# First stage rebuilt by chunks on a transposed x, in a gated cross-attention and mixture-of-experts kernel

## The edit

A second copy of x is given to the kernel transposed, so x needs no first normalisation and no first transpose: Wv has its column means taken out on the chip (`weight_means`, `centre_weights`), and the values of a chunk come from raw transposed x. The layernorm's factor cancels in the cosine; the bias is multiplied by the deviation instead. The row of deviations and the row of inverse text norms of a chunk go out to memory and come back broadcast over the partitions (`broadcast_scales`, on GpSimd's queue). The text side is done chunk by chunk, four ahead. Adding the product to x moves from GpSimd to VectorE (`attend`), the second normalisation from VectorE to ScalarE (`normalise2`). The loads are issued chunk by chunk, some from ScalarE's queue; the shared weights are split in the pieces of `PIECES`; the five experts that were loaded during the first stage are loaded after it, with the others. The second transposes and the router of a chunk are in the next chunk's round, after `values`. The second and third stage are the same.

```diff
+        CTX = ring(4, [2, CW])
+        XT = ring(3, [KD, CW])
+        TT = ring(5, [CW])
+        SQT = ring(2, [CW])
+        BC = ring(3, [2, CW])
+        VT = ring(2, [CW])
...
-        CUT_ORDER = [(e - 1, raw_slot(e)) for e in range(CTX_FROM, E)] + [(E - 1, STAGE[:, 0, :])]
-        EARLY = len(CUT_ORDER) - 1
-        CUT_ORDER += [(e - 1, raw_slot(e)) for e in range(UNDER + 1, CTX_FROM - 1)] + [(CTX_FROM - 2, STAGE[:, 1, :])]
+        CUT_ORDER = [(e - 1, raw_slot(e)) for e in range(UNDER + 1, E)] + [(E - 1, STAGE[:, 0, :])]
         LATE = len(CUT_ORDER)
-        CUT_ORDER += [(e - 1, raw_slot(e)) for e in range(1, UNDER)] + [(UNDER - 1, STAGE[:, 0, :])]
+        CUT_ORDER += [(e - 1, raw_slot(e)) for e in range(1, UNDER)] + [(UNDER - 1, STAGE[:, 1, :])]
...
-        NSMALL = 5 * 16
         WP = WSH // NC
...
+            def load_ctx(c):
+                sp.dma_start(CTX[c % 4][0:KT], ctx_k[:, :, c * CW:(c + 1) * CW]).then_inc(ld_ctx[c % 4], 16)
+            def load_xt(c):
+                sp.dma_start(XT[c % 3], xt_k[:, :, c * CW:(c + 1) * CW]).then_inc(ld_xt[c % 3], 16)
+            def load_x(c):
+                sp.dma_start(X[:, of(c), :], x_tiles[:, of(c), :]).then_inc(ld_x[c], 16)
+            load_ctx(0)
+            sp.dma_start(gates_in[:, 0:1], g_xattn.partition_broadcast(P)).then_inc(ld_gates, 16)
+            sp.dma_start(gates_in[:, 1:2], g_ffn.partition_broadcast(P)).then_inc(ld_gates, 16)
+            sp.dma_start(bvc[:, :], bv.rearrange("(p o) -> p o", o=1)).then_inc(ld_gates, 16)
+            load_x(0)
+            sp.dma_start(wv[:, :, :], wv_t.rearrange("(k p) h -> p k h", p=P)).then_inc(ld_wv, 16)
+            load_ctx(1)
+            load_xt(0)
+            load_x(1)
+            sp.wait_ge(t_mm, 1)
+            load_ctx(2)
+            load_x(2)
+            load_xt(1)
+            sp.dma_start(rw[:, :, :], router_w.rearrange("(k p) e -> p k e", p=P)).then_inc(ld_rw, 16)
+            sp.wait_ge(t_mm, 2)
+            load_ctx(3)
...
+                sp.wait_ge(v_mm, i + 1)
+                load_x(4 + i)
+                load_shared(i)
+            load_x(7)
             sp.wait_ge(c_ready, 1)
...
-                             xtd[u * P:(u + 1) * P, :]).then_inc(ld_xtc[u], 16)
-            with sp.Fori(3, NC) as c:
-                store_chunk(c)
+                sp.dma_start(xtd[c * P:(c + 1) * P, :], XHL.rearrange("p a k n -> p (a k n)")).then_inc(st_xt, 16)
+                if c == 3:
+                    sp.wait_ge(st_xt, 4 * 16)
+                    for u in range(2):
+                        sp.dma_start(XTC[:, u, :, :, :].rearrange("p a k n -> p (a k n)"),
+                                     xtd[u * P:(u + 1) * P, :]).then_inc(ld_xtc[u], 16)
             sp.wait_ge(st_rows, NC * 16)
             sp.wait_ge(st_xt, NC * 16)
-            sp.wait_ge(added, 2 * NC)
             sp.wait_ge(r_mm, NC)
-            for m in range(EARLY, LATE):
...
-            def diagonal(c, first=False):
-                if first:
-                    pool.wait_ge(rt_ready, 1)
-                else:
-                    pool.wait_ge(rb, c)
-                pool.tensor_tensor(DG, ident[:, :].unsqueeze(1).to_broadcast([P, TPC, P]),
-                                   rt[:, ds(c * TPC, TPC)].unsqueeze(2).to_broadcast([P, TPC, P]),
...
-            def add_attention(c):
-                for u in range(2):
-                    pool.wait_ge(cos_done, c * 2 + (u + 1))
-                    xs = X[:, ds(c * TPC + 2 * u, 2), :]
-                    pool.tensor_tensor(xs, xs, M[:, 2 * u:2 * u + 2, :], ALU.add).then_inc(added, 1)
...
+            def broadcast_scales(c):
+                pool.wait_ge(sct, c + 1)
+                pool.dma_start(scales[c:c + 1, :].rearrange("o (r q) -> (o r) q", q=P), SCT[:, c % 2, :])\
+                    .then_inc(st_sc, 16)
+                pool.wait_ge(st_sc, (c + 1) * 16)
+                if c >= 3:
+                    pool.wait_ge(cos_done, (c - 2) * 2)
+                pool.dma_start(BC[c % 3].rearrange("p a n -> p (a n)"), scales[c, :].partition_broadcast(P))\
+                    .then_inc(ld_bc[c % 3], 16)
+            for c in range(3):
+                broadcast_scales(c)
+            for c in range(NC):
+                cut(c)
+                if c + 3 < NC:
+                    broadcast_scales(c + 3)
             for n in range(POOL_FROM, POOL_TO):
                 pool.wait_ge(s_ghi, n + 1)
...
+            def value_squares(c):
+                act.wait_ge(vt, c + 1)
+                if c >= 1:
                     act.wait_ge(n_mm, c)
-                act.activation(SQV, bank[5][:, :], ACT.Square, bias=bvc[:, :]).then_inc(v_sqr, 1)
...
+            def normalise2(c):
+                act.wait_ge(nmr_ready, c + 1)
+                if c >= 1:
+                    act.wait_ge(t2, c * 2)
+                    act.wait_ge(st_rows, c * 16)
+                for k in range(TPC):
+                    t = c * TPC + k
+                    last = act.activation(XL2[:, k, :], X[:, t, :], ACT.Identity, bias=nmr[:, t:t + 1],
+                                          scale=rs2[:, t:t + 1])
+                last.then_inc(xl2, 1)
...
+            for c in range(NC):
+                for n in PIECES[c]:
+                    act.wait_ge(ld_shared[(n + 1) * WP // (KD * SH) if n < 7 else 2], 16)
+                    weights_hi(n)
+                if c + 2 < NC:
+                    scale_rows(c + 2)
+                if c + 3 < NC:
+                    text_norms(c + 3)
+                    deviation1(c + 3)
+                if c >= 1:
+                    lag(c - 1, 0)
+                if c + 1 < NC:
+                    value_squares(c + 1)
+                if c >= 1:
+                    lag(c - 1, 1)
+                deviation2(c)
+                if c + 1 < NC:
+                    value_norms(c + 1)
+                if c + 4 < NC:
+                    text(c + 4)
+                normalise2(c)
...
+            def statistics1(c):
+                dve.wait_ge(ld_x[c], 16)
+                for t in range(c * TPC, (c + 1) * TPC):
+                    last = dve.bn_stats(st1[:, t, :], X[:, t, :])
+                in_turn(last)
+                for t in range(c * TPC, (c + 1) * TPC):
+                    last = dve.bn_aggr(mv1[:, t, :], st1[:, t, :])
+                last.then_inc(ag1, 1)
+            def centre_weights():
+                dve.wait_ge(mean_mm, 1)
+                for k in range(KD):
+                    last = dve.scalar_tensor_tensor(out=wv[:, k, :], in0=bank[5][:, 0:H], scalar=-1.0 / D,
+                                                    in1=wv[:, k, :], op0=ALU.mult, op1=ALU.add)
+                last.then_inc(wv_ready, 1)
+            def text_scales(c):
+                dve.wait_ge(sd1_ready, c + 1)
+                dve.reciprocal(rstd1[:, of(c)], SC[:, c, TPC:2 * TPC])
+                dve.wait_ge(t_sqrt, c + 1)
+                in_turn(dve.scalar_tensor_tensor(out=tn[:, of(c)], in0=tn[:, of(c)], scalar=TINY, in1=tn[:, of(c)],
+                                                 op0=ALU.max, op1=ALU.max))
+                dve.reciprocal(SC[:, c, 0:TPC], tn[:, of(c)]).then_inc(rt_ready, 1)
+            def biased_values(c):
+                dve.wait_ge(v_mm, c + 1)
+                dve.wait_ge(ld_bc[c % 3], (c // 3 + 1) * 16)
+                if c >= 2:
+                    dve.wait_ge(dot, (c - 1) * 2)
+                    dve.wait_ge(v_sqr, c - 1)
+                dve.scalar_tensor_tensor(out=VT[c % 2], in0=BC[c % 3][:, 1, :], scalar=bvc[:, :], in1=bank[5][:, :],
+                                         op0=ALU.mult, op1=ALU.add).then_inc(vt, 1)
...
+                in_turn(dve.scalar_tensor_tensor(out=vn[:, of(c)], in0=vn[:, of(c)], scalar=TINY, in1=vn[:, of(c)],
+                                                 op0=ALU.max, op1=ALU.max))
+                in_turn(dve.reciprocal(rv[:, of(c)], vn[:, of(c)]))
+                dve.scalar_tensor_tensor(out=rvt[:, of(c)], in0=rv[:, of(c)], scalar=tg[:, 0:1], in1=ones[:, 0:TPC],
+                                         op0=ALU.mult, op1=ALU.mult)
+                in_turn(dve.scalar_tensor_tensor(out=cap[:, of(c)], in0=vn[:, of(c)], scalar=INV_EPS,
+                                                 in1=rstd1[:, of(c)], op0=ALU.mult, op1=ALU.mult))
...
             def attend(c):
                 for u in range(2):
                     dve.wait_ge(dot, c * 2 + (u + 1))
-                    dve.wait_ge(m_ready, c * 2 + (u + 1))
+                    if c >= 1 and u == 0:
+                        dve.wait_ge(added, c * 2)
                     for i in range(2):
-                        last = dve.scalar_tensor_tensor(out=M[:, 2 * u + i, :], in0=M[:, 2 * u + i, :], scalar=INV_EPS,
-                                                        in1=bank[u][:, i * D:(i + 1) * D],
+                        t = c * TPC + 2 * u + i
```

(180 more changed lines are left out.)

394 lines of the change are left out of this document (135 added, 259 removed).

## The program it belongs to

```python
# xattn: v from the layer-normed x, t from the context, cosine of every v with every t of the batch
v = layernorm(x) @ Wv.T + bv            # 256 -> 128
t = ctx @ Wt.T + bt                     # 192 -> 128
dots = einsum('bih,bjh->bij', v, t)     # 256 x 256 for each batch, as wide as x
x = x + tanh(g_xattn) * dots / maximum(|v_i| * |t_j|, 1e-8)
# ffn on the layer-normed x
h = layernorm(x)
shared = (silu(h @ sw1) * (h @ sw2)) @ sw3               # 256 -> 1024 -> 256
scores = sigmoid(h @ router_w)                           # 16 experts
top2 = top_k(scores + expert_bias, 2)
routed = sum over the 2 chosen experts of swiglu(h) * score   # 256 -> 256 -> 256
x = x + tanh(g_ffn) * (shared + routed)
```

## Baseline

| | |
|---|---|
| median of 3 runs | 590.83 us (590.64 to 592.37) |
| the profiled execution | 594.96 us, span 593.2 us, granted TensorE clock 0.965 on average |
| TensorE busy | 559.5 us (94%) |
| VectorE busy | 387.7 us (65%) |
| ScalarE busy | 250.7 us (42%) |
| GpSimd busy | 275.5 us (46%) |
| chain that ended last, by engine | TensorE 74%, VectorE 14%, GpSimd 3%, ScalarE 3% |

### Profiler output for the unedited kernel

One profiled execution on the slowest core, in us unless ns is written; L12 is line 12 of the kernel. 1 busy time (PEld: TensorE's weight loads), 2 busy tenths in 40 slices (PEclk: granted clock), 3 DMA queues, 4 the chain that ended last, 5 costly groups with the idle time before them and its releaser, 6 DMA issues.

```text
span 593.2 us, 11185 instructions
## 1 busy us (share of the span) xinstructions
PE 559.5 (94%) x3334; PEld 363.4 (61%) x3334; DVE 387.7 (65%) x878; ACT 250.7 (42%) x546; POOL 275.5 (46%) x269
## 2 busy tenths in 40 slices
PE   4998987899999999999899999999999999999997
PEld 2576675776455556665566666666666655555554
DVE  1556989876888676766666556665566536667765
ACT  2355744566224555545433344333443332323322
POOL 1003654343526777876444333443344035776770
PEclk9688979789999999999999999999999999999999
DMA  8977314123924110002233333333344223374442
GB/s 213 259 266 255 108 71 177 71 106 110 329 77 141 58 53 10 28 0 63 78 115 107 108 114 116 111 109 109 114 110 111 68 62 107 90 230 121 129 144 70
DMA packets 52384, 69.97 MB, mean 118 GB/s; under 512 B 8256, under 2 KB 44416, under 8 KB 52336
## 3 DMA queue, kind: packets, MB, share of 16 engines
q1 hardware_dynamic: 42816, 48.41, 25.5%
q0 software_dynamic: 8944, 18.83, 11.7%
q10 hardware_dynamic: 576, 2.10, 1.1%
HBM read 46.30 MB, written 23.01 MB: 117 GB/s over the span
## 4 chain that ended last, share of the span: by engine, by line
PE 74%; DVE 14%; issue 4%; POOL 3%; ACT 3%; DMA 2%; SPq 1%; DVEq 0%; ACTq 0%; POOLq 0%
PE bank L1351 22%; PE bank L1433 17%; PE bank L1372 12%; PE bank L1453 9%; PE bank L1442 3%; PE bank L1422 3%; PE bank L1209 3%; POOL X L476 2%; DMA WR<-in_ctx_t 2%; DVE WR L810 2%; PE bank L1198 1%; DVE st L838 1%; DVE X L1026 1%; DVE G L1048 1%; DVE WS L865 1%
## 5 line engine op out<-in xcount | busy, mean ns | idle before, releaser
L1351 PE MATMUL bank<-XTC,WS 128*128 128x512 f16 x768 | 176.2, 379 | 0.0
L529 POOL DMA_INDIRECT ROWS<-xrow,idx x79 | 76.0, 962 | 108.7 <-PE bank L1422 103.6
L1351 PEld LDWEIGHTS bank<-XTC,WS 128*128 128x128 f16 x768 | 75.2, 98 | 76.9
L1433 PE MATMUL bank<-WR,XTB 128*128 x474 | 115.2, 379 | 0.6 <-issue 0.6
L1372 PE MATMUL bank<-WS,GS 128*128 128x256 f16 x768 | 94.4, 273 | 7.9 <-DVE GS L1054 4.6
L1372 PEld LDWEIGHTS bank<-WS,GS 128*128 128x128 f16 x768 | 73.2, 98 | 34.3 <-DVE GS L1054 12.0
L546 POOL DMA_INDIRECT ROWS<-yrow,posi x64 | 65.5, 1023 | 53.7 <-DMA yrow<-ROWS 23.1
L512 POOL DMA_INDIRECT slot_token<-tokid,sloti x64 | 72.4, 1132 | 23.6 <-issue 19.2
L1124 DVE SCALAR_TENSOR_TENSOR G<-bank,SIL 128x256 f32<-128x256 f32 x79 | 33.5, 425 | 75.4 <-ACT SIL L734 75.3
L734 ACT ACTIVATE SIL<-bank 128x256 f32<-128x256 f32 x79 | 30.3, 383 | 113.8 <-PE bank L1433 113.8
L1048 DVE SCALAR_TENSOR_TENSOR G<-bank,SIL 128x512 f32<-128x512 f32 x63 | 43.5, 690 | 52.4 <-ACT SIL L678 52.0
(11 more groups left out here) (143 smaller groups left out, 710.7 us busy)
## 6 DMA issues: line engine op xcount, KB each, us to landing
yrow<-ROWS SPq DMA_DIRECT2D x79, 128.0 KB, 1.9
WR<-in_routed_w SPq DMA_DIRECT2D x39, 256.0 KB, 5.6
X<-in_x SPq DMA_DIRECT2D x4, 1024.0 KB, 15.9
xrow<-STAGE SPq DMA_DIRECT2D x8, 512.0 KB, 2.9
xtd<-STAGE SPq DMA_DIRECT2D x8, 512.0 KB, 2.6
out<-X SPq DMA_DIRECT2D x7, 512.0 KB, 3.2
WR<-in_ctx_t SPq DMA_DIRECT2D x4, 768.0 KB, 14.0
WR<-in_shared_w SPq DMA_DIRECT2D x3, 1024.0 KB, 15.6
```

Of the source, the lines that this page charges most:

```text
L529: pool.indirect_dma_start(out=XG[:, u, :], out_offset=None, in_=xrow, in_offset=bass.IndirectOffsetOnAxis(ap=idx[:, b:b + 1].bitcast(U32), ...
L1351: last = pe.matmul(acc[:, :], WS[:, wx, at:at + P], XTC[:, u, xx, k, :], start=(k == 0 and m == 0), stop=(k == KD - 1 and m == 2))
L1433: last = pe.matmul(bank[u][:, :], XTB[:, u, xx, k, :], w, start=(k == 0 and m == 0), stop=(k == KD - 1 and m == 2))
```

## Forecast, written ahead of the run

VectorE was taken to bound the first-stage rounds: first attend at 29 us, seven rounds of 11.2 us, last dots 19.5 us earlier; less 2 us for expert loads, 590.8 - 17.5 = 573 us, range 562 to 588.

## Measured

The edit cost 2.4% of the run time.

The changed kernel is slower: 603.38 us median of 10 runs (601.04 to 607.17) against 590.2 us of the kernel before (10 runs beside it), a ratio of 1.0242 with a 95% interval of 1.0203 to 1.0281, some 13 us. The profiled execution of before (594.96 us) was itself 4.8 us above its median, and that of after (605.62 us) 2.2 us above its own, so of the 13 us the two traces show 10.7.

The account below looks back on a forecast made before the run.

Parts of the forecast that it names:

- Where the first stage ends, and that the later stages move with it: First stage ends when TensorE starts the shared expert, at 131.2 us before; what the second stage starts earlier it ends earlier.
- the five expert loads: Second stage: five more experts must be loaded beside it, for which 2 us of the gain were taken off.
- VectorE's work per round: First-stage rounds: from 12.7 us, normalisations removed, additions, biased values and statistics added, leaving 11.4 us early and 9.6 late.
- the short instructions: First-stage rounds on VectorE: some four short instructions added by the change, about 0.7 us together.
- That this work sets the round: First-stage rounds: VectorE bounds them, at 11.2 us on average with hand-overs; ScalarE and TensorE near 9 to 10.5.
- the strongest rival: Every round: the broadcast comes late behind GpSimd's cut and store; rounds 14.5 us, end near 600 us; slower 0.09.
- casts held up by late expert loads: Late expert loads hold up the casts, in the case of 14.5 us rounds that ends near 600 us; slower 0.09.
- The start: Start of the first stage: first attend at 29 us in place of 49.95, needing one chunk of each input.
- the base of the sum: Whole kernel: the gain of 17.5 us was taken off 590.8 us, giving 573.

## Looking back

### Why the prediction was wrong

**The main cause.** The change sends for each chunk's broadcast of the scales in GpSimd's program behind the cut of the chunk three back. That cut waits for ScalarE copies that stand behind the value squares of a chunk, which themselves wait for the broadcast sent one turn before. So each late round is a whole turn: values, squares, copies, cut, store, broadcast, 17.0 us in the turn from the sixth chunk's values (99.79 us) to the seventh's (116.76). The turns before and after it took 13.6 and 13.8 us. With the broadcast put ahead of the cut and nothing else changed, the kernel took 590.57 us instead of 603.38, 12.8 us of the 13 lost; 3.6 us of them came in the third round, where TensorE then had the full clock for matmuls that it had done at half. With no broadcast at all the seven rounds took 85.9 us, with the swapped order 86.4, and as the change has it 100.3.

**Where the first stage ends, and that the later stages move with it: right.** I took the start of the shared expert as what sets the time. It moved from 131.2 to 140.7 us, and the remainder of the span was 462.0 and 463.2 us. In the traces of all seven changed kernels this remainder lies between 462.6 and 463.4 us. So the five expert loads that now stand beside the second stage, for which I took off 2 us, cost about 1, if they are what makes the difference.

**VectorE's work per round: near in number, partly by luck.** I counted 11.4 us early and 9.6 late, some 10.6 on average. Measured are 71.5 us in seven rounds, 10.2 each. But I started from the length of a round (12.7 us) and not from what VectorE is busy in it (22.5 us in two rounds, 11.3 each); from there the same count gives 9.2. The missing 1.0 us is in one of the short instructions that I had at 0.7 us for four: of four elements a partition, it took 8.0 us in seven rounds, 1.88 us in each of the four in which it met GpSimd's cut.

**That this work sets the round: the step that failed.** I took 11.2 us a round "on average", VectorE's sum with a little for hand-overs. The rounds took 14.3, and seven times that difference is 22 of the 30 us between 573 and 603.4. Before, VectorE was busy for 86% of the rounds and a sum of its work was nearly the round; I carried that over to a program in which a round depends on a store, a load and four engines' order. I counted how long each engine works and not who releases whom. I had named the way round as the strongest rival, rounds of 14.5 us because the broadcast waits behind the cut and its own store, ending near 600 us, and gave slower 9%. That rival is what happened in the last three rounds, and its time was within 3.4 us. But it had the broadcast late in every round, and the first two took 11.8 and 10.8 us. Its other half, casts held up by late expert loads, would show in the remainder, which grew by 1 us. I hadn't followed the cut's own wait back to the values. That takes no run: it can be read in the two programs, where the ring closes without any slack. Nor is VectorE what sets the rounds once the order is put right: TensorE, which I had at up to 10.5 us a round, is then busy 11.5 (80.6 us of 86.4, at a granted clock of 0.76), and the chain of waits of these rounds runs through its matmuls for 74% of the time.

**The start: the gain was too large.** I had the first attend at 29 us; it came at 37.5, which is most of the other 8 us. The 4 KB of scales took 4.55 us to store and the broadcast 8.64 us to land, beside the first loads. After them stood the fourth text matmuls at half clock (3.75 us) ahead of the norms and the dots:

```profile
13.59 0.27 ACT SCT L584
...
14.17 4.55 DMA scales<-SCT
...
19.02 8.64 DMA WR<-scales
```

The context's transfer of before took 11.2 us, and the smaller one of after took 3.56: that part of the reasoning held. Leaving out the way through memory brought the first dots from 35.3 to only 31.4 us.

**Transfers in the rounds: a second loss, not foreseen.** The pacing of the late loads puts them beside the first row store, which landed 10.5 us after its issue, and made the third round 19.4 us, with the half clock that followed. Without the pacing the store landed after 4.2 us and the kernel took 599.34 us in place of 603.38, and with it taken away and the broadcast ahead 585.23 us, 5.3 below the broadcast ahead alone.

**The clock: a consequence in the late rounds, a cost elsewhere.** My sum had no term for it. The granted clock was 0.74 over the rounds after and 0.85 before. At the start it fell to 0.50 at about 24.5 us, between waits of TensorE of 1.4 and 4.8 us, and stayed there up to 44.2 us, that is at 1.2 of 2.4 GHz. Unread filler matmuls in five waits brought 4.2 us, about 3 of them at the start, and left the last three rounds at 44.1 us together against 44.4. The Trainium skill tells of the same pattern, in "TensorE: Matmul & The Clock Gate", "HAM oscillation — how this bites in real kernels": a kernel that waits for a transfer in each tile begins each tile at the lower clock. The trace agrees as to what follows a wait: in the one of 4.5 us before 101.25 us the clock fell from 1.00 to 0.50, and it stayed there up to 109 us. The filler run shows that in the late rounds here lifting the clock alone doesn't shorten the rounds while the ring stands. With the broadcast ahead of the cut it probably does cost: TensorE is busy for 80.6 of the 86.4 us, and the fifth round, 15.3 us, went at a clock of 0.61. No run here had filler in those rounds.

**What remains.** With both causes taken away the kernel is at 585.2 us, where I had forecast 573. Against my terms, the first dots are still at 35.5 us, and the rounds take 11.6 us in place of 11.2; the shared expert starts at 121.1 us, where I had put it at 111.7. That is 9.4 of the 12.2 us. The rest is in the base of the sum: I read 131.2 us from an execution of 594.96 us and took what was gained against it off the median of 590.8. Behind the first stage the granted clock was 1.00 in the traces of before and after alike, and the remainders differ by 1 us, so the 4.1 us between that execution and the median lie most likely in the first stage. Against them stands about 1 us that I took off too much for the expert loads. VectorE's work in the rounds is the same before and after (71.0 and 70.7 us): the removed normalisation is paid for by the additions, the biased values, and by what the last section tells. With both causes gone VectorE is busy for 87% of the rounds and TensorE for 94%, at a clock of 0.79. Which of the two would have to be relieved first, no run here shows.

### What to carry to other kernels

Where a transfer is sent for "three chunks ahead", look at what stands before it in the issuing engine's program, and follow that instruction's wait back. If it leads to the consumer of the previous transfer, the lookahead is nil, and each round is a full turn of the ring. An engine's work per round bounds the round from below only; add up the ring, too, with the landing times of its transfers beside other traffic. Put the issue of a transfer ahead of work that waits for something late, and loads with slack where no store waits behind them.

### What the runs showed of the hardware that was not expected

A VectorE instruction of four elements a partition (L856) took 1.88 us where it otherwise takes 0.16. VectorE's and then GpSimd's timeline of the kernel after (start us, us busy):

```profile
56.85 0.17 DVE L855 RECIPROCAL WR<-WR 128x4 f32<-128x4 f32 x1
57.06 1.88 DVE L856 SCALAR_TENSOR_TENSOR WR<-WR 128x4 f32<-128x4 f32 x1
58.86 1.39 DVE L783 BATCH_NORM_STATS2 WR<-X 128x6 f32<-128x256 f32 x4
...
122.99 0.16 DVE L856 SCALAR_TENSOR_TENSOR WR<-WR 128x4 f32<-128x4 f32 x1
```

```profile
56.63 2.29 POOL L471 TENSOR_TENSOR STAGE<-STAGE 128x1024 f16<-128x1024 f32 x1 [14.38 <-ACT STAGE L621]
58.88 0.55 POOL L476 DMA_DIRECT2D scales<-SCT  x1
```

The instruction ended when GpSimd's cut ended (58.94 and 58.92 us), while the reciprocal ahead of it, with one operand, took its usual 0.17. The Trainium skill, in "SBUF — State Buffer", "SBUF: two separate sides", says that VectorE instructions with two inputs in SBUF and GpSimd instructions that read SBUF exclude one another for the whole instruction. The trace agrees. Over the rounds of the kernel after this one line has 8.0 us of VectorE's time for seven instructions: four took 1.88 us, beside a cut, and three 0.16. The two pairs of VectorE's splits of the shared weights (L862) that met a cut took 3.7 us, where two take 1.9 elsewhere. Together that is 10.6 of VectorE's 71.5 us. So the cut takes time of VectorE as well as its own.

The first normalisation of the kernel before was slow beside GpSimd too. Four of its instructions (L810, a line of the kernel before), of 256 elements a partition, took 1.38 us while GpSimd did nothing (15 to 45 us), and 4.38 us beside GpSimd's addition to x and its cut. VectorE's timeline at both places, and GpSimd's at the second:

```profile
24.16 1.38 DVE L810 TENSOR_SCALAR WR<-X,mean,rstd 128x256 f32<-128x256 f32 x4
...
83.95 4.38 DVE L810 TENSOR_SCALAR WR<-X,mean,rstd 128x256 f32 x4
```

```profile
83.03 2.55 POOL L476 TENSOR_TENSOR X<-X,WR 128x512 f32 x2 [6.82 <-DVE WR L828]
```

So some 3.3 of the 4.9 us that I counted for it in a round (1,284 ns against 409 for each instruction) came on top of what it takes alone. Why, no run here shows.

Small transfers aren't short beside large ones: the 4 KB store landed after 1.5 to 7.5 us in the kernel after, the 512 KB broadcast after 3.7 to 8.6 us, each eight times.
